# Attention steps of two head pairs with float32 row-tiled scores

**Profiler page.** The page is one execution under the profiler, slowest core; times in us unless marked ns, Lnnn a source line. Parts: engine busy times, 40 slices in busy tenths (PEclk is TensorE's granted clock), DMA queues, the critical chain, the costliest instruction groups (busy, mean ns, idle before and its releaser), DMA issues. The chain is left out here.

```text
span 380.0 us, 8404 instructions
## 1 busy us (share of the span) xinstructions
PE 330.7 (87%) x2541; PEld 284.6 (75%) x2541; DVE 269.8 (71%) x778; ACT 284.8 (75%) x1159; POOL 98.9 (26%) x100
## 2 busy tenths in 40 slices
PE   1769799989988998899889988998899889359996
PEld 0657689778976897688778977896789668348895
DVE  5258586997699669976997699769973993640565
ACT  3569895999599959995999589968995894245131
POOL 3056441233113321432143214321432144100000
PEclk9999899999999999999999999999999999768999
DMA  6930000000000000000000000000000073000024
GB/s 197 345 99 3 0 3 8 0 3 1 8 3 1 2 6 0 0 0 6 0 0 0 6 0 0 0 0 0 0 0 1 2 164 61 1 0 2 0 85 138
DMA packets 10081, 10.88 MB, mean 29 GB/s; under 512 B 810, under 2 KB 9194, under 8 KB 10058
## 3 DMA queue, kind: packets, MB, share of 16 engines
q1 hardware_dynamic: 9578, 9.69, 8.7%
q0 software_dynamic: 208, 0.40, 0.5%
q10 hardware_dynamic: 272, 0.52, 0.4%
HBM read 8.51 MB, written 2.10 MB: 28 GB/s over the span
## 5 line engine op out<-in xcount | busy, mean ns | idle before, releaser
L299 POOL TENSOR_TENSOR prob<-prob,prob_rec 128x480 f32<-128x480 f32 x64 | 63.8, 997 | 157.3 <-DVE prob_rec L695 157.3
L410 ACT ACTIVATE prob<-scores_ps,neg_max 128x120 f32<-128x120 f32 x256 | 89.0, 372 | 5.1 <-DVE neg_max L683 5.0
L410 ACT ACTIVATION_READ_ACCUMULATOR prob<-scores_ps,neg_max 128x1 f32 x256 | 56.2, 220 | 0.0
L683 DVE TENSOR_REDUCE neg_max<-scores_ps 128x4 f32<-128x480 f32 x64 | 41.5, 650 | 10.4 <-PE scores_ps L913 10.0
L913 PE MATMUL scores_ps<-k_h,q_h 128*128 128x240 f32 x128 | 40.6, 317 | 9.1 <-DVE k_l L617 7.3
L913 PE MATMUL proj_ps<-xT_h,wq_h 128*128 128x256 f32 x128 | 42.7, 334 | 6.3 <-issue 3.9
L361 ACT ACTIVATE probT<-probT_ps 120x512 f32<-120x512 f32 x64 | 38.2, 596 | 11.8 <-PE probT_ps L966 11.8
L976 PE MATMUL attn_ps<-probT,v 120*64 120x256 f32 x256 | 41.8, 404 | 2.7 <-DVE attn_l L617 2.7
L913 PEld LDWEIGHTS proj_ps<-xT_h,wq_h 128*128 128x128 f32 x128 | 24.9, 194 | 21.1 <-issue 20.7
L361 ACT ACTIVATE attn_h<-attn_ps 128x256 fp32r<-128x256 f32 x64 | 24.9, 389 | 20.0 <-PE attn_ps L976 20.0
L966 PE MATMUL probT_ps<-ident,prob 128*120 128x128 f32 x256 | 38.8, 275 | 0.2 <-POOL prob L299 0.2
(11 more groups left out here) (171 smaller groups left out, 944.3 us busy)
## 6 DMA issues: line engine op xcount, KB each, us to landing
out_dram<-out_t SPq DMA_DIRECT2D x8, 256.0 KB, 2.1
x_all<-in_x_dram SPq DMA_DIRECT2D x1, 1792.0 KB, 16.2
slot_in<-in_L_xattn_Wo_dram SPq DMA_DIRECT2D x1, 1024.0 KB, 17.6
w_t<-in_L_ffn_w_dram SPq DMA_DIRECT2D x1, 1024.0 KB
slot_in<-in_L_xattn_Wq_dram ACTq DMA_DIRECT2D x1, 512.0 KB, 4.7
wk<-in_L_xattn_Wk_dram SPq DMA_DIRECT2D x1, 512.0 KB, 7.6
wv<-in_L_xattn_Wv_dram SPq DMA_DIRECT2D x1, 512.0 KB, 10.6
slot_in<-in_L_xattn_Wq_dram SPq DMA_DIRECT2D x1, 512.0 KB, 11.5
```

Of the source, the lines that this page charges most:

```text
L299: nc.gpsimd.tensor_tensor(pr, pr, prob_rec[:, r, :].unsqueeze(2).broadcast_to([P, NT * 2, M]), ALU.mult).then_inc(prob_ready, 1)
L410: last = nc.scalar.activation(prob[:, r, t, h, :], scores_ps[r][:, j * M:(j + 1) * M], ACT.Exp, bias=neg_max[:, r, j:j + 1], accum_out=pro ...
L683: V.tensor_reduce(neg_max[:, r, :], scores_ps[r][:, 0:4 * M].rearrange("p (j m) -> p j m", m=M), axis=AX.X, op=ALU.max, negate=True).then_ ...
```

**Starting point.**

- time, median of 3 runs: 383.97 us (381.25 to 384.39)
- the profiled execution's own time: 381.84 us
- its span: 380.0 us
- busy over the span: TensorE matmul, weight load: 330.7 us (87%), 284.6 us (75%)
- busy: VectorE, ScalarE, GpSimd: 269.8 us (71%), 284.8 us (75%), 98.9 us (26%)
- pairs of heads in 112 to 276 us (136 exponentials, 4 per pair): 34, so 4.82 us per pair
- ScalarE, mean of one, 112 to 276 us: high q 413 ns, copy of v 277 ns, high attention 388 ns, copy of transposed probabilities 596 ns (1 each per pair)
- VectorE, mean of one, 112 to 276 us: low q 415 ns, low attention 421 ns (1 each per pair)
- ScalarE, mean of one on 512 columns: high xn2 637 ns, high xT 607 ns (1 each per sequence)
- VectorE, mean of one on 512 columns: low xn2T 691 ns; scaling of dispatch 658 ns and of combine 350 ns on 256 columns (2 each per sequence)

**Computes.**

```python
def attention(q, kv, Wq, Wk, Wv, Wo, bo):
    qh = (q @ Wq).reshape(B, N, 16, 64).transpose(0, 2, 1, 3)
    kh = (kv @ Wk).reshape(B, M, 16, 64).transpose(0, 2, 1, 3)
    vh = (kv @ Wv).reshape(B, M, 16, 64).transpose(0, 2, 1, 3)
    attn = softmax(einsum('bhnd,bhmd->bhnm', qh, kh) * 64 ** -0.5, axis=-1)
    out = einsum('bhnm,bhmd->bhnd', attn, vh)
    return out.transpose(0, 2, 1, 3).reshape(B, N, 1024) @ Wo + bo

def ffn(x, ln_gamma, ln_beta, mu, scale, w1, b1, w2, b2):
    xn = layernorm(x) * ln_gamma + ln_beta
    logits = einsum('bnd,des->bnes', l2norm(xn, -1) * scale, l2norm(mu, 0))
    dispatch = softmax(logits, axis=1)
    combine = softmax(logits.reshape(B, N, E * S), axis=-1).reshape(B, N, E, S)
    slot_in = einsum('bnd,bnes->besd', xn, dispatch)
    h = gelu(einsum('besd,edh->besh', slot_in, w1) + b1[None, :, None, :])
    return einsum('besd,bnes->bnd', einsum('besh,ehd->besd', h, w2) + b2[None, :, None, :], combine)

x = x + tanh(g_xattn) * attention(layernorm(x), ctx_512, Wq, Wk, Wv, Wo, bo)
x = x + tanh(g_ffn) * ffn(layernorm(x), ln_gamma, ln_beta, mu, scale, w1, b1, w2, b2)
```

**Change tried.** A step is now two pairs of heads, and all loops are unrolled. The scores are plain float32 products over the 64 rows of one head, and the two heads of a pair use the two halves of the array's rows and write to two banks; q, k and v are kept as single float32 tiles. The query projection of two pairs fills one bank, keys and values are projected and copied for four pairs at a time through the same bank, and maxima, high and low attention parts are taken for two pairs at once, while exponentials, reciprocals, scaling and transposed probabilities stay one pair each. The scores now have one set of banks instead of two. The output projection runs in every step for the two pairs before and accumulates in a bank of its own. Routing pieces stand at other places in the step, the slot inputs one sequence later. GpSimd scales the dispatch and combine weights, which VectorE did, and VectorE makes the high part of xn2 (here `xn2_h`), which ScalarE did. The context of all sequences is loaded at once.

```diff
-        scores_ps = [bank(f"scores_ps{i}") for i in range(2)]
-        proj_ps = [bank(f"proj_ps{i}") for i in range(2)]
...
+        scores_ps = top.enter_context(nc.psum_tensor("scores_ps", [P, 2, 512], F32))
+        proj_ps = bank("proj_ps")
         probT_ps = bank("probT_ps")
         attn_ps = bank("attn_ps")
+        y_ps = bank("y_ps")
         misc_a = bank("misc_a")
         misc_b = bank("misc_b")
...
-            q_h = sb(attention, "q_h", [P, QR, N], F32R)
-            k_h = sb(attention, "k_h", [P, QR, K2], F32R)
+            q_t = sb(attention, "q_t", [P, 2, 2, N])
+            k_t = sb(attention, "k_t", [P, 2, 4, M])
+            v_t = sb(attention, "v_t", [M, 2, 4, P])
+            prob = sb(attention, "prob", [P, 2, 2, 2, NT, M])
+            probT = sb(attention, "probT", [M, 2, 2, N])
...
+            def normalise(i, u):
+                pool.wait_ge(rec_ready, 2 * i + u + 1)
+                pr = prob[:, i % 2, u, :, :, :]
+                nc.gpsimd.tensor_tensor(pr, pr, prob_rec[:, i % 2, u, :, :].unsqueeze(3).broadcast_to([P, 2, NT, M]),
                                         ALU.mult).then_inc(prob_ready, 1)
...
-            def proj_high(b, p):
-                copy(q_h[:, q, :], ps[:, 0:N], QK_SCALE)
                 for h in range(2):
-                    c = slice(h * HEAD, (h + 1) * HEAD)
-                    copy(k_h[c, q, h * M:(h + 1) * M], ps[c, N:N + M])
-                copy(v[:, p % VR, :], ps[0:M, N + M:N + M + P]).then_inc(projh_ready, 1)
...
+            def k_copy(c):
+                act.wait_ge(k_done, c + 1)
+                wait(act, scores_done, 2 * c - 2)
+                copy(k_t[:, c % 2, :, :].rearrange("p j m -> p (j m)"), proj_ps[:, 0:4 * M]).then_inc(k_ready, 1)
+            def v_copy(c):
+                act.wait_ge(v_done, c + 1)
+                wait(act, attn_done, 2 * c - 2)
+                copy(v_t[:, c % 2, :, :].rearrange("m j d -> m (j d)"), proj_ps[0:M, :]).then_inc(v_ready, 1)
...
+            def exps(i, u):
+                act.wait_ge(negmax_ready, i + 1)
+                wait(act, probT_done, 2 * i + u - 3)
                 for h in range(2):
+                    for t in range(NT):
+                        j = (u * NT + t) * M
+                        last = nc.scalar.activation(prob[:, i % 2, u, h, t, :], scores_ps[:, h, j:j + M], ACT.Exp,
+                                                    bias=neg_max[:, i % 2, h, u, t:t + 1],
+                                                    accum_out=prob_sum[:, i % 2, u, h, t:t + 1])
                 last.then_inc(exp_done, 1)
...
+            def probT_copy(i, u):
+                act.wait_ge(probT_done, 2 * i + u + 1)
+                wait(act, attn_done, i)
...
+            def attn_high(i):
+                act.wait_ge(attn_done, i + 1)
+                wait(act, y_done, i - 1)
+                copy(attn_h[:, i % 2, :, :].rearrange("p u n -> p (u n)"), attn_ps[:, :]).then_inc(attnh_ready, 1)
...
+            for i in range(-1, ND + 1):
+                b, d = divmod(i, DUOS)
+                if b >= 1 and d == 1:
+                    guess2(b - 1)
+                if i >= 1:
+                    attn_high(i - 1)
+                if b >= 1 and d == 2:
+                    guess3(b - 1)
+                if b >= 1 and d == 3:
+                    comb_exp(b - 1)
+                    disp_exp(b - 1)
+                if b >= 2 and d == 0:
+                    slot_in_copy(b - 2)
+                if 0 <= b < B - 1 and d == 0:
+                    guess1(b + 1)
+                if 0 <= b < B - 1 and d == 1:
+                    xT_high(b + 1)
+                if 0 <= i < ND:
+                    probT_copy(i, 0)
+                if i < ND - 1:
+                    exps(i + 1, 0)
+                if b >= 1 and d == 2:
+                    logits_scaled(b - 1)
+                if i < ND - 1:
+                    exps(i + 1, 1)
+                if 0 <= i < ND:
+                    probT_copy(i, 1)
+                if i == -1:
+                    ctxT_copy(1)
+                    wo_high(0)
+                if 0 <= i < 3:
+                    wo_high(i + 1)
+                if b >= 1 and d == 1:
+                    square_sums(b - 1)
+                if k_chunk(i) is not None:
+                    k_copy(k_chunk(i))
+                if v_chunk(i) is not None:
+                    v_copy(v_chunk(i))
+                if b >= 1 and d == 1:
+                    xn2T_high(b - 1)
+                if b >= 1 and d == 3:
+                    disp_high(b - 1)
+                    combT_high(b - 1)
...
+            def q_copy(i):
+                dve.wait_ge(q_done, i + 1)
+                wait(dve, scores_done, i - 1)
+                V.tensor_scalar(q_t[:, i % 2, :, :].rearrange("p u n -> p (u n)"), proj_ps[:, :], QK_SCALE, None,
+                                ALU.mult).then_inc(q_ready, 1)
+            def maxima(i):
+                dve.wait_ge(scores_done, i + 1)
+                V.tensor_reduce(neg_max[:, i % 2, :, :, :].rearrange("p h u t -> p h (u t)"),
+                                scores_ps[:, :, 0:4 * M].rearrange("p h (j m) -> p h j m", m=M),
                                 axis=AX.X, op=ALU.max, negate=True).then_inc(negmax_ready, 1)
...
+            q_copy(0)
+            for i in range(-1, ND + 1):
+                b, d = divmod(i, DUOS)
+                if i >= 1:
+                    attn_low(i - 1)
+                if i < ND - 1:
+                    maxima(i + 1)
+                if b >= 1 and d == 1:
+                    x1_gamma(b - 1)
+                    x1_hat(b - 1)
+                if 0 <= b < B - 1 and d == 1:
+                    xT_low(b + 1)
+                if b >= 1 and d == 2:
+                    token_scale(b - 1)
+                if b >= 1 and d == 3:
+                    comb_reciprocal(b - 1)
+                    disp_reciprocal(b - 1)
+                if 0 <= b < B - 1 and d == 0:
+                    norm1_stats(b + 1, x_loaded)
+                if i < ND - 1:
+                    reciprocals(i + 1, 0)
+                if i < ND - 2:
+                    q_copy(i + 2)
+                if i < ND - 1:
+                    reciprocals(i + 1, 1)
+                if 0 <= b < B - 1 and d == 0:
+                    norm1(b + 1)
+                if b >= 1 and d == 0:
+                    x1_stats(b - 1)
+                if b >= 1 and d == 1:
+                    xn2_high(b - 1)
+                    guard_norm(b - 1)
+                    xn2T_low(b - 1)
+                if b >= 1 and d == 2:
+                    comb_max(b - 1)
+                    disp_max(b - 1)
+                if b >= 1 and d == 3:
+                    disp_low(b - 1)
+                    combT_low(b - 1)
...
+            def project_q(i):
+                b, d = divmod(i, DUOS)
+                pe.wait_ge(xTl_ready, b + 1)
+                if k_chunk(i - 3) is not None:
+                    pe.wait_ge(k_ready, k_chunk(i - 3) + 1)
+                if v_chunk(i - 3) is not None:
+                    pe.wait_ge(v_ready, v_chunk(i - 3) + 1)
+                for u in range(2):
+                    c = slice((2 * d + u) * P, (2 * d + u + 1) * P)
+                    last = product(proj_ps[:, u * N:(u + 1) * N],
+                                   [(wq_h[:, k, c], wq_l[:, k, c], xT_h[:, b % 2, k, :], xT_l[:, b % 2, k, :])
+                                    for k in range(DC)])
+                last.then_inc(q_done, 1)
+            def project_k(c):
+                b, j = divmod(c, 2)
+                pe.wait_ge(ctxT_ready, b // 4 + 1)
+                for k in range(4):
+                    w = slice((4 * j + k) * P, (4 * j + k + 1) * P)
+                    last = nc.tensor.matmul(proj_ps[:, k * M:(k + 1) * M], wk[:, w], ctxT[:, b, :], start=True, stop=True)
+                last.then_inc(k_done, 1)
+            def project_v(c):
+                b, j = divmod(c, 2)
+                pe.wait_ge(ctxT_ready, b // 4 + 1)
+                nc.tensor.matmul(proj_ps[0:M, :], ctxT[:, b, :], wv[:, 4 * j * P:4 * (j + 1) * P], start=True, stop=True)\
+                    .then_inc(v_done, 1)
+            def score(i):
+                pe.wait_ge(q_ready, i + 1)
+                pe.wait_ge(k_ready, i // 2 + 1)
+                wait(pe, exp_done, 2 * i)
+                for u in range(2):
+                    for t in range(NT):
+                        o = slice((u * NT + t) * M, (u * NT + t + 1) * M)
+                        for h in range(2):
+                            d = slice(h * HEAD, (h + 1) * HEAD)
+                            last = nc.tensor.matmul(scores_ps[:, h, o], q_t[d, i % 2, u, t * P:(t + 1) * P],
+                                                    k_t[d, i // 2 % 2, 2 * (i % 2) + u, :], start=True, stop=True)
                 last.then_inc(scores_done, 1)
...
+            def attend(i):
+                pe.wait_ge(probT_ready, 2 * i + 2)
+                pe.wait_ge(v_ready, i // 2 + 1)
```

(125 more changed lines are left out.)

542 lines of the change are left out of this document (147 added, 395 removed).

**Predicted.** No single engine was taken to bound the kernel before; a chain would set the new step: 7.8 + 0.8 = 8.6 us against 9.64, 32 us over eight sequences. 384 - 32 + 2 = 354 us, 336 to 376 us 8 times in 10.

**Effect.** Change in run time: +12.6%.

The changed kernel takes 432.26 us (median of 4 runs, 430.48 to 433.32) against 382.61 us for the kernel before on the same chip (380.97 to 384.39). The ratio is 1.126, 95% interval 1.119 to 1.132: 12.6% slower, where 354 us was forecast. The profiled execution spans 429.5 us.

The account below looks back on a forecast made before the run.

Parts of the forecast that it names:

- the forecast gain of 30 us: Whole kernel: 32 us saved over eight sequences, about 2 us given back at start-up, from 384 to 354 us.
- a step of 8.6 us: Loop over heads: two pairs take a 7.8 us chain plus 0.8 us of routing work, against 9.64 us before.
- What the engines do less: ScalarE and VectorE, per pair: each loses about 1 us through dropped high and low parts and dispatch and combine scaling.
- The half-array float32 scores: TensorE's scores: six matmuls, about 0.78 us a pair, become eight half-array passes, about 0.4 us if halves run together.
- The strongest way to a slower kernel: Halves don't run together (0.8 us per step), FFN pieces delay the chain (0.5): about 396 us; slower by over 1%: 0.08.
- The chain of a step: Two pairs, from scores through maxima, exponentials, second probability copy and attention product to chunk and routing piece: 7.8 us.
- the 0.8 us: Allowance per step for routing work in the chain's way on ScalarE and VectorE.
- the single set of score banks: Reason given why a step of two pairs is set by a chain: the scores have one set of banks.
- Start and end: Outside the loop: start-up gives back about 2 us (larger context load, earlier tables, deeper fill); the end stays.

**Why the prediction was wrong.**

**The main cause.** The change made the step a closed ring in which the engines take turns: scores, maxima, eight exponentials, copy of the second transposed probabilities, attention product, routing piece and key/value chunk, and only then the next scores. ScalarE copied the probabilities that the attention product needs behind all eight exponentials of the next step, and TensorE projected the chunk and the routing pieces behind that product. So the stages of the ring ran one after another: a sequence took 42.6 us, of which TensorE was busy 34.1, where the kernel before took 38.6. Moving that one copy between the exponentials took the kernel from 432.3 to 395.7 us, and projecting the chunk ahead of the product, during that product's wait, took it alone to 399.9 us with the mean granted clock as low as before (0.940 and 0.936); with the copy moved and two more orders mended (maxima ahead of the low attention part, three routing or norm pieces behind the first exponentials) and not an instruction changed it took 381.2 us, where the kernel before takes 385.4 on that chip. So the orders hold the whole loss, directly and through the granted clock, which rose from 0.936 to 0.977 with them. They do not give the forecast gain of 30 us: that a step of 8.6 us can be had was not shown, the best was 9.4 us (37.5 for four).

**What the engines do less: right, and without visible effect.** It was forecast that ScalarE and VectorE each lose about 1 us per pair, 64 us in all. ScalarE lost 52.1 and VectorE 58.6 us of busy time. It did not shorten the changed kernel, where no engine was the limit: ScalarE is busy 54% and VectorE 49% of the changed kernel's span.

**The half-array float32 scores: right in kind, optimistic in size.** Two pairs' scores take 1.09 us from first start to the next matmul (254.03 to 255.12 us), 0.55 per pair, against 0.78 before and 0.4 forecast. The two halves of the rows do run together: eight products of 120 columns over half the rows (sixteen recorded matmuls) take 1.09 us, while four key projections, also float32 of 120 columns but over all rows, take 0.98 us (241.46 to 242.44). The strongest way to a slower kernel that was named, halves that don't run together, did not happen; the kernel became slower by another way. The Trainium skill, "TensorE: Matmul & The Clock Gate", section "The mechanism", says that tiles in different rows of the array can work at the same time, and this trace agrees.

**The chain of a step: the step of the prediction that failed.** The prediction saw that the step is a chain and summed it to 7.8 us, with 0.8 for routing work in its way: 8.6 us. It measured 10.7 us (42.63 us for four). The term that failed is the 0.8 us: in the four steps of a sequence, the stretches ahead of maxima and exponentials took 3.9, 2.0, 2.4 and 1.2 us, 2.4 in the mean, which is 1.6 of the 2.1 us that the step is over the forecast. The reason that was given for the chain, the single set of score banks, did not close it either: in the step from 242.44 us the banks were free at 251.4 us and the next scores started at 254.03, behind the product and the chunk in TensorE's order. The pieces that were summed are nearly right: in the step from 242.44 us, scores 1.16 (1.0 forecast), maxima 1.06 (1.2), exponentials 2.68 (2.8), copy 0.70 (0.6), product 1.01 (0.9), chunk 1.05 (1.3 with a routing piece). In this step, the longest of the four, the work in the way took 1.84 us between scores and maxima and 2.09 us between maxima and exponentials. The low attention part and two low routing parts are ahead of the maxima on VectorE; slot inputs, an Ln/Exp pair that waits for VectorE, and a copy are ahead of the exponentials on ScalarE. They are not only long, they come late. The high parts that VectorE waits for are made by ScalarE behind its copy of the keys, and that copy waited 3.08 us, until 242.54 us, for the chunk that TensorE projects behind the attention product. An engine takes its instructions in the order of its program, and short work that waits for its input holds up what stands behind it: the first low routing part on VectorE began at 243.63 us after 4.45 us of idleness, just as the scores ended (243.60), and the maxima stood behind it and two more. The Trainium skill, "TensorE: Matmul & The Clock Gate", section "Architectural detail: the array is 16× 32×32, not 1× 128×128", calls the queues of ScalarE and VectorE strictly first in, first out; nothing in these traces contradicts it, and putting the maxima one instruction earlier took 0.9 us off a sequence at full clock and 18.9 us off the kernel.

**Why a chain of 10.7 us was dear.** Two pairs took 9.64 us before. There, scores ran two pairs ahead of the transposes in two banks, and the attention product was one pair behind the transposes, so that its copied operand had a step's time to arrive; TensorE was busy 38.4 of 41 us. It was wrong to compare 8.6 with 9.64 as if the 1 us between were safe: the estimate was a sum of durations with a small allowance and no term for lateness, and an error of a quarter in it was enough to turn 8% faster into 12.6% slower.

**What lies outside the loop.** Start and end were forecast at +2 us and 0. The first scores start 2.1 us later, as said. The end costs 7.5 us: 3.3 us between the last attention product and the experts, and 4.2 us in the experts and stores. Windows of the changed kernel up to the experts' start (389.8 us) and beyond, and then of the kernel before (344.5 us):

```profile
380.00:390.00 10.00, 5.61 (x23) 4.31 (x22) 3.00 (x6) 4.12 (x12) 2.04 (x2) 0.50 0.00 1
390.00:400.00 10.00, 10.00 (x76) 9.83 (x76) 0.20 (x1) 5.94 (x17) 0.00 (x0) 0.83 0.01 2
```

```profile
336.00:344.00 8.00, 5.02 (x20) 4.07 (x20) 3.76 (x10) 3.47 (x11) 0.00 (x0) 0.58 0.00 0
344.00:354.00 10.00, 9.54 (x85) 9.40 (x86) 1.03 (x2) 6.59 (x18) 0.00 (x0) 0.99 0.01 2
```

The experts begin at a granted clock of 0.83 instead of 0.99, after TensorE had been mostly waiting; 0.50 is the 1.2 GHz level. Which part of the 7.5 us is the clock and which GpSimd's scaling of dispatch and combine (3.15 us of wait ahead of the dispatch transposes against 2.69 before) was not tried. With the three orders mended, the experts and stores took 36.9 us without any edit there (341.17 to 378.1). The mean granted clock of this stretch was 1.00 in the kernel before (35.5 us), 0.95 with the orders mended (36.9 us) and 0.87 in the changed kernel (39.7 us), so its length goes with the clock.

**What stays open.** How the 51 us divide among the orders is not settled. The copy alone gives 36.6 and the maxima alone 18.9 us, 55.5 in sum, and both together about 42; at full clock they add up, with 3.3 and 0.9 us a sequence, so what does not add up lies mainly outside such sequences, and the clock is the likely cause, which no run held fixed. The chunk alone gives 32.3 us and was not tried together with the others. Whether the single set of score banks costs anything by itself was not tried: in the changed kernel the exponentials of the step shown end at 251.4 us and the next scores start at 254.03, so there the banks were free 2.6 us before they were used, while TensorE was at its product and chunk.

**What to carry to other kernels.**

When the busy time of the engines that a change relieves falls as planned and the kernel slows down all the same, write one step down as a ring, from one instruction to the same one a step later, and look for work that stands in the ring only by its place in an engine's order. A chain estimate must hold, for each engine it passes, what stands ahead of the needed instruction and when that gets its own input; durations with 0.8 us for the rest gave 8.6 us for a step of 10.7. Copies that feed the oldest stage belong ahead of the new stage's long work, and projections that nobody waits for yet belong into the wait ahead of the stage that does wait.

**What the runs showed of the hardware.**

Two float32 matmuls over 64 rows each, in the two halves of the array's rows and into two banks, cost about 0.27 us together (1.09 us for four such pairs of 120 columns, 254.03 to 255.12 us), against 0.25 us for one over all 128 rows (four in 0.98 us, 241.46 to 242.44 us). The halves thus overlap nearly fully. The maxima of 960 columns took 1.15 us against 0.65 for 480, so the wide form saves 0.15 us of 1.3.

TensorE's granted clock in the changed kernel was 1.00 from 58 to 65 us, 0.50 from 66 to 69 us and 1.00 again from 70 us. It fell when TensorE, after 2.18 us of waiting for the copied probabilities, began the product at 65.54 us; that product took 1.93 us instead of 1.08. It was 0.50 again from 76 to 82 us, after a wait of 2.04 us ahead of the transposes at 74.45 us. The Trainium skill, "TensorE: Matmul & The Clock Gate", section "What's actually happening", says that the throttled state is the default and activity releases it; drops behind waits agree with that. But the wait of 2.04 us ahead of the product at 131.35 us left the clock at 1.00, so these traces do not show what decides it. In size it is a second-order effect here: the sequence from 210.35 us at 0.96 was 1.05 us longer than the one at 1.00.
